# First loads of the dense part on ScalarE's queue, and a dense part with contiguous sums, two result banks and weights loaded last

## What was changed

The loads of chunk 0's sums and of the first two pieces of `cw1` are issued by ScalarE instead of SyncE, under the same waits. In the dense part VectorE copies each chunk's sums, in 4 pieces, from the loaded layout (sample, column) to `s_cols` (column, sample), from which TensorE reads contiguous 128-wide columns; a buffer of loaded sums is free when its copies are done. `ps_z1` and `z1_b` have two buffers, the transposes of a chunk come behind the first piece of the next one, the transposes of the first layer's sums behind chunk 1, and their half of the first dense layer ahead of the last chunk's transposes. The weights of the dense layers are the last loads on SyncE's queue. The loops over chunks are unrolled.

```diff
--- before.py
+++ after.py
@@ -116,12 +116,12 @@
         dense_layers(nc, dense_t, cw1, w1, b1, w2, b2, w3, scr_s, scr_z, s_out, z0_st, ident, reused, first_in, y)
 
 
-def load_sums(sp, dst, scr_s, c, signal):
-
-    sp.dma_start(dst[0:GT * K], scr_s[c, 0:GT].rearrange("t x b g -> (t x) b g")).then_inc(signal, 16)
+def load_sums(eng, dst, scr_s, c, signal):
+
+    eng.dma_start(dst[0:GT * K], scr_s[c, 0:GT].rearrange("t x b g -> (t x) b g")).then_inc(signal, 16)
     for t in range(GT):
         r = GT * K + F8 * t
-        sp.dma_start(dst[r:r + F8], scr_s[c, GT + t, 0:F8]).then_inc(signal, 16)
+        eng.dma_start(dst[r:r + F8], scr_s[c, GT + t, 0:F8]).then_inc(signal, 16)
 
 
 def first_operands(reused):
@@ -405,31 +405,13 @@
                 if part is not None:
                     store_prepared(*next_half(c, h), part)
 
-            def first_loads(t):
-
-                s_rows, *pieces = first_operands(reused)
-                if t == STEPS - 1:
-
-                    sp.wait_ge(xt_ps, B // Q * TG + 1)
-                    sp.wait_ge(prep_seq, 2 * CH * KPREP + 1 + KPREP)
-                    load_sums(sp, s_rows, scr_s, 0, first_in[0])
-
-                    sp.wait_ge(main_done, B // Q * TG + 1)
-                    sp.wait_ge(split_seq, B // Q * KPL + 1)
-                    sp.wait_ge(z0_ps, B // Q + 1)
-                    sp.dma_start(pieces[0], cw1[:, 0:PIECE]).then_inc(first_in[1], 16)
-                if t == STEPS:
-
-                    sp.wait_ge(phi_ready, B // Q * NPAIR + 1)
-                    sp.dma_start(pieces[1], cw1[:, PIECE:2 * PIECE]).then_inc(first_in[2], 16)
-
             blank_half(0)
             sp.wait_ge(image_out, 16)
             for part in range(SEG):
                 store_prepared(0, 0, part)
             blank_half(1)
             sp.wait_ge(image_out, 2 * 16)
-            pipeline(sp, tick, first_loads)
+            pipeline(sp, tick)
             sp.wait_ge(z0_out, 16 * Q * (2 * CH - 1) + 1)
 
 
@@ -755,7 +737,25 @@
                 if on(c, m):
                     spread(m, 3)
 
-            pipeline(act, tick)
+            def first_loads(t):
+
+                s_rows, *pieces = first_operands(reused)
+                if t == STEPS - 1:
+
+                    act.wait_ge(xt_ps, B // Q * TG + 1)
+                    act.wait_ge(prep_seq, 2 * CH * KPREP + 1 + KPREP)
+                    load_sums(act, s_rows, scr_s, 0, first_in[0])
+
+                    act.wait_ge(main_done, B // Q * TG + 1)
+                    act.wait_ge(split_seq, B // Q * KPL + 1)
+                    act.wait_ge(z0_ps, B // Q + 1)
+                    act.dma_start(pieces[0], cw1[:, 0:PIECE]).then_inc(first_in[1], 16)
+                if t == STEPS:
+
+                    act.wait_ge(phi_ready, B // Q * NPAIR + 1)
+                    act.dma_start(pieces[1], cw1[:, PIECE:2 * PIECE]).then_inc(first_in[2], 16)
+
+            pipeline(act, tick, first_loads)
 
 
         @block.tensor
@@ -946,29 +946,33 @@
 
         s_first, *cw1_pieces = first_operands(reused)
         n_first = len(cw1_pieces)
+        n_pieces = (GP + PIECE - 1) // PIECE
         cw1_pieces += [sb(f"cw1_piece{g // PIECE}", [R1, min(PIECE, GP - g), J]) for g in range(n_first * PIECE, GP, PIECE)]
         s_rows = [s_first, sb("s_rows1", [R1, P, GP])]
+        s_cols = sb("s_cols", [R1, GP, P])
         w1_sb = sb("w1_sb", [P, 4, H1])
         w2_sb = sb("w2_sb", [P, n1, H2])
         w3_sb = sb("w3_sb", [P, n2])
         b1_sb = sb("b1_sb", [P, n1])
         b2_sb = sb("b2_sb", [P, n2])
-        z1_b = sb("z1_b", [P, J])
+        z1_b = sb("z1_b", [P, 2, J])
         z0_b = sb("z0_b", [P, CH, J])
         z0_t = sb("z0_t", [P, 2, B])
         z1_t = sb("z1_t", [P, 2, B])
         h1 = sb("h1", [P, n1, B])
-        h2 = sb("h2", [P, n2, B])
+        h2 = z0_t
         y_sb = sb("y_sb", [1, B])
-        ps_z1 = psum("ps_z1")
+        ps_z1 = [psum(f"ps_z1_{i}") for i in range(2)]
         ps_t = psum("ps_t")
         ps_h = [psum(f"ps_h{i}") for i in range(4)]
 
-        z_rows = [(0, z0_t, 0, P), (1, z0_t, 1, J - P), (2, z1_t, 0, P), (3, z1_t, 1, J - P + DD)]
+        z0_rows = [(0, 0, P), (1, 1, J - P)]
+        z1_rows = [(2, 0, P), (3, 1, J - P + DD)]
         cw1_in = first_in[1:] + [sem(f"cw1_in{i}") for i in range(n_first, len(cw1_pieces))]
         srow_in = [first_in[0], sem("srow_in1")]
         weights_in = sem("weights_in")
-        z1_ps = sem("z1_ps")
+        s_turned = sem("s_turned")
+        piece_done = sem("piece_done")
         z1_sb = sem("z1_sb")
         z1t_ps = sem("z1t_ps")
         z1t_sb = sem("z1t_sb")
@@ -988,11 +992,6 @@
                 w = min(PIECE, GP - g)
                 sp.dma_start(cw1_pieces[g // PIECE][:], cw1[:, g:g + w]).then_inc(cw1_in[g // PIECE], 16)
             load_sums(sp, s_rows[1], scr_s, 1, srow_in[1])
-            for i, r0, rows in ((0, 0, P), (1, P, J - P), (2, J, P), (3, J + P, J - P + DD)):
-                sp.dma_start(w1_sb[0:rows, i], w1[r0:r0 + rows]).then_inc(weights_in, 16)
-            for dst, src in ((w2_sb, w2), (w3_sb, w3), (b1_sb, b1), (b2_sb, b2)):
-                sp.dma_start(dst[:], src).then_inc(weights_in, 16)
-            sp.dma_start(z1_t[J - P:J - P + DD, 1], dense_t).then_inc(weights_in, 16)
             for i in range(Q):
                 sp.dma_start(scr_z[:, CH * STEPS - SEG:, ZW * i:ZW * i + ZW], z0_st[K * i:K * i + Q, 1]).then_inc(z0_last, 16)
             sp.wait_ge(z0_last, 16 * Q)
@@ -1000,11 +999,16 @@
                 sp.dma_start(z0_b[K * q:K * q + K], scr_z[q].rearrange("(c s) j -> s c j", c=CH)).then_inc(z0_in, 16)
             for c in range(2, CH):
 
-                sp.wait_ge(z1_ps, c - 1)
+                sp.wait_ge(s_turned, (c - 1) * n_pieces)
                 if c == CH - 1:
 
                     sp.wait_ge(s_out, CH * STEPS * SOUT + 1)
                 load_sums(sp, s_rows[c % 2], scr_s, c, srow_in[c % 2])
+            for i, r0, rows in ((0, 0, P), (1, P, J - P), (2, J, P), (3, J + P, J - P + DD)):
+                sp.dma_start(w1_sb[0:rows, i], w1[r0:r0 + rows]).then_inc(weights_in, 16)
+            sp.dma_start(z1_t[J - P:J - P + DD, 1], dense_t).then_inc(weights_in, 16)
+            for dst, src in ((w2_sb, w2), (w3_sb, w3), (b1_sb, b1), (b2_sb, b2)):
+                sp.dma_start(dst[:], src).then_inc(weights_in, 16)
             sp.wait_ge(h_sb, n1 + n2 + 1)
             sp.dma_start(y, y_sb[:]).then_inc(y_out, 16)
             sp.wait_ge(y_out, 16)
@@ -1012,41 +1016,45 @@
         @block.tensor
         def _(pe):
 
-            pe.sem_inc(z1t_ps, 1)
-
             def turn(c):
 
-                pe.wait_ge(z1_sb, c + 2)
-                pe.wait_ge(z1t_sb, c + 1)
+                pe.wait_ge(z1_sb, c + 1)
+                if c:
+                    pe.wait_ge(z1t_sb, c)
                 for h, j0, w in ZC:
-                    mm = nc.tensor.transpose(ps_t[0:w, h * P:h * P + P], z1_b[:, j0:j0 + w], ident[:])
+                    mm = nc.tensor.transpose(ps_t[0:w, h * P:h * P + P], z1_b[:, c % 2, j0:j0 + w], ident[:])
                 mm.then_inc(z1t_ps, 1)
 
-            with pe.Fori(0, CH // 2) as pair:
-                for i in range(2):
-                    c = pair * 2 + i
-                    pe.wait_ge(srow_in[i], pair * (16 * S_LOADS) + 16 * S_LOADS)
-
-                    pe.wait_ge(z1_sb, c + 1)
-                    for g in range(GP):
-                        if g % PIECE == 0:
-                            pe.wait_ge(cw1_in[g // PIECE], 16)
-                        mm = nc.tensor.matmul(ps_z1[:, 0:J], s_rows[i][:, :, g], cw1_pieces[g // PIECE][:, g % PIECE, :],
+            for c in range(CH):
+                if c >= 2:
+
+                    pe.wait_ge(z1_sb, c - 1)
+                for n in range(n_pieces):
+                    if c == 0:
+                        pe.wait_ge(cw1_in[n], 16)
+                    pe.wait_ge(s_turned, c * n_pieces + n + 1)
+                    for g in range(n * PIECE, min(GP, n * PIECE + PIECE)):
+                        mm = nc.tensor.matmul(ps_z1[c % 2][:, 0:J], s_cols[:, g, :], cw1_pieces[n][:, g - n * PIECE, :],
                                               start=(g == 0), stop=(g == GP - 1))
-                    mm.then_inc(z1_ps, 1)
-                    turn(c)
-            pe.wait_ge(z0_in, 16 * Q)
-            for h, j0, w in ZC:
-                for c in range(CH):
-                    mm = nc.tensor.transpose(ps_h[h][0:w, c * P:c * P + P], z0_b[:, c, j0:j0 + w], ident[:])
-                mm.then_inc(z0t_ps, 1)
+                    mm.then_inc(piece_done, 1)
+                    if n == 0 and c:
+                        turn(c - 1)
+                if c == 1:
+                    pe.wait_ge(z0_in, 16 * Q)
+                    for h, j0, w in ZC:
+                        for i in range(CH):
+                            mm = nc.tensor.transpose(ps_h[h][0:w, i * P:i * P + P], z0_b[:, i, j0:j0 + w], ident[:])
+                        mm.then_inc(z0t_ps, 1)
```

(59 more changed lines are left out.)

## What the kernel has to compute

```python
def cin(inputs, params):                       # inputs: B x 40 x 32
    res, outs = inputs, []
    for wq, wk, wv, cw in params:              # two layers, 200 outputs each
        phi = einsum('bfk,bgk->bkfg', inputs * wk, res * wq)
        alpha = softmax(phi, axis=2)
        x = alpha * transpose(inputs * wv, (0, 2, 1))[:, :, :, None]
        out = einsum('bkc,cj->bjk', x.reshape(B, K, -1), cw[0])
        outs.append(out)
        res = out
    return concatenate(outs, axis=1).sum(axis=-1)      # B x 400
h = concatenate([cin(e, params), dense_ctx], axis=1)   # B x 416
h = maximum(h @ W_top1 + b_top1, 0.0)                  # 512
h = maximum(h @ W_top2 + b_top2, 0.0)                  # 256
y = h @ W_top3
```

## The kernel as it stood

| what | before |
|---|---|
| median of 3 runs | 2799.69 us (2798.38 to 2805.77) |
| profiled execution, its own time | 2819.37 us |
| span of its profile | 2817.3 us |
| TensorE busy | 2566.9 us, 91% |
| VectorE, ScalarE, GpSimd busy | 2114.9 (75%), 1814.9 (64%), 1948.7 us (69%) |
| L620 on VectorE, 128x2000 f32 | mean 2219 ns |
| 2541 to 2553 us | DMA share 1.01, 224 GB/s, granted clock 0.93 |
| 2553 to 2593 us | TensorE busy 0.53 us, granted clock 0.54, DMA share 0.83, 124 GB/s |
| 2593 to 2631 us | last steps of the pipeline, TensorE busy 18.94 us |
| 2631 to 2681 us | dense part, chunk 0 and wait for chunk 1: TensorE busy 34.62 us, 166 GB/s |
| 2720 to 2790 us | dense part, chunks 2 and 3: TensorE busy 68.62 us, DMA share 0.26 |

### Its profile

The page is one execution under the profiler, slowest core; times in us unless marked ns, Lnnn a source line. Parts: engine busy times, 40 slices in busy tenths (PEclk is TensorE's granted clock), DMA queues, the critical chain, the costliest instruction groups (busy, mean ns, idle before and its releaser), DMA issues. The chain is left out here.

```text
span 2817.3 us, 86706 instructions
## 1 busy us (share of the span) xinstructions
PE 2566.9 (91%) x32220; PEld 1884.6 (67%) x32220; DVE 2114.9 (75%) x1564; ACT 1814.9 (64%) x4246; POOL 1948.7 (69%) x1489
## 2 busy tenths in 40 slices
PE   0499999999999999999999999999999999993689
PEld 0367777777777767766767777667777777761587
DVE  2488898888888888887888888878888888872100
ACT  0277777777777777776777777767777777772001
POOL 6799877777989866677989767678998677640000
PEclk9899999999999999999999999999999999996799
DMA  4867766766677666666677666666776667668770
GB/s 121 118 157 167 176 167 163 169 170 168 157 174 172 164 161 174 165 159 163 166 163 173 158 165 171 161 157 168 167 165 172 170 159 170 169 166 145 144 135 0
DMA packets 888063, 444.41 MB, mean 158 GB/s; under 512 B 601940, under 2 KB 884644, under 8 KB 886357
## 3 DMA queue, kind: packets, MB, share of 16 engines
q1 hardware_dynamic: 881077, 435.33, 64.3%
q0 software_dynamic: 6560, 3.39, 1.3%
HBM read 242.74 MB, written 206.65 MB: 160 GB/s over the span
## 5 line engine op out<-in xcount | busy, mean ns | idle before, releaser
L620 DVE TENSOR_TENSOR ex<-ex,ps_r 128x2000 f32<-128x2000 f32 x512 | 1114.9, 2219 | 216.6 <-ACT ps_r L698 214.0
L678 ACT ACTIVATE ex<-ps_phi 128x400 f32<-128x400 f32 x2560 | 1134.0, 519 | 104.1 <-PE ps_phi L795 103.4
L795 PE MATMUL ps_phi<-t_rows,reused 128*128 128x200 bf16 x5120 | 649.1, 255 | 68.9 <-ACT ex L678 43.7
L858 PE MATMUL ps_o<-reused,xt 128*128 128x200 f32 x3328 | 674.2, 342 | 0.0
L806 PE MATMUL ps_z<-ex,zsel 128*32 128x200 f32 x10240 | 646.9, 342 | 0.2 <-ACT ex L678 0.2
L507 POOL TENSOR_TENSOR reused<-reused 128x1600 f32<-128x1600 f32 x128 | 464.7, 3630 | 250.1 <-DVE reused L650 249.2
L795 PEld LDWEIGHTS ps_phi<-t_rows,reused 128*128 128x128 bf16 x5120 | 455.1, 122 | 269.6 <-ACT ex L678 172.9
L858 PEld LDWEIGHTS ps_o<-reused,xt 128*128 128x128 f32 x3328 | 554.1, 193 | 2.2
L687 ACT COPY xt<-ps_phi 128x384 f32<-128x384 f32 (+2 forms) x512 | 246.5, 481 | 284.2 <-PE ps_phi L848 281.9
L824 PE MATMUL ps_s<-ex,vst 128*32 128x200 f32 x8192 | 403.2, 338 | 25.3 <-DVE ex L620 24.8
L848 PE MATMUL ps_phi<-ident,reused 128*128 128x128 f32 (+1 forms) x1664 | 292.9, 290 | 128.6 <-POOL reused L507 116.6
(11 more groups left out here) (71 smaller groups left out, 1745.0 us busy)
## 6 DMA issues: line engine op xcount, KB each, us to landing
scr_r<-rz SPq DMA_DIRECT2D x128, 800.0 KB, 4.5
r_rows<-scr_r SPq DMA_DIRECT2D x256, 400.0 KB
t_rows<-scr_t SPq DMA_DIRECT2D x128, 400.0 KB, 4.2
reused<-scr_d SPq DMA_DIRECT2D x512, 80.0 KB
scr_t<-t_split SPq DMA_DIRECT2D x256, 150.0 KB
scr_s<-s_st SPq DMA_DIRECT2D x512, 50.2 KB
scr_t<-t_split SPq DMA_DIRECT2D x128, 100.0 KB
scr_d<-in_blank SPq DMA_DIRECT2D x2, 5280.0 KB, 23.5
```

The lines of the kernel that those rows point to most:

```text
L620: nc.vector.tensor_tensor(e, e, ps_r[qh][:, 0:2 * G].unsqueeze(1).to_broadcast([P, FG, 2 * G]), ALU.mult).then_inc(norm_done, 1)
L678: nc.scalar.activation(ex[par][:, j, 2 * qh:2 * qh + 2, :].rearrange("p q g -> p (q g)"), slot("p", p)[:, 0:2 * G], ACT.Exp).then_inc(ex_r ...
L795: mm = nc.tensor.matmul(slot("p", p)[:, i * G:i * G + G], a_diag[par][:, q * KH + kh, fg:KL * F:FG], t_rows[par][:, q * KH + kh, :], start ...
L858: mm = nc.tensor.matmul(ps_o[:, 0:J], xt[:, g, i * P:i * P + P], cw0_sb[:, ct, :], start=(ct == 0), stop=(ct == CT - 1))
```

## Timing with the edit

Change in run time: -0.75%.

The changed kernel took 2780.41 us (median, 2778.57 to 2785.80, 4 runs) against 2802.72 us (2798.38 to 2805.77, 4 runs): a ratio of 0.9925, 95% interval [0.9903, 0.9947], or 22 us less. Run again on another chip its ratio was 0.9932 [0.9914, 0.9949].

A forecast was written before the change was run, and what follows sets the result against it. The prediction took the kernel's unoverlapped end, the last two batch steps and then the dense part, to be set by transfers and TensorE. Its terms, 18 + 10 + 14 + 6 = 48 us, led from 2799.7 to 2752 us; range 2732 to 2778.

The forecast's parts named there:

- shorter stop in the last full step: Last full pipeline step: large loads on their own queue no longer precede the small store; half of ScalarE's 40.4 us stop, 18 us.
- third load of sums earlier: Dense part: with the weights last on SyncE's queue, the third load goes out some 10 us earlier; 10 us.
- faster matmuls: Dense part: contiguous weight columns bring a matmul instruction from 247 to 195 ns; 7 us in each of the last two chunks.
- fourth load nearer: Dense part: a buffer is free after the copy instead of the matmuls, so the fourth load follows the third closely; 6 us.
- The rival on the slow side: Strided copies cost four times the estimate, 39 us a chunk, while shared DMA engines keep the stop: about 2812 us; chance 0.03.

## Looking back

### Why the direction was right and the size twice too large

The forecast was 48 us less, as 18 (shorter stop in the last full step), 10 (third load of sums earlier), 14 (faster matmuls) and 6 (fourth load nearer), and its range, 2732 to 2778 us, ended just below the measured 2780.4; 22 us came. In the profiles, 1.5 us of the gain lie ahead of the dense part and 21.6 in it: 12.7 from contiguous weights, 6.9 from the order of the loads, 2.0 not isolated. The dense part is counted from its first load to the store of y.

**The main cause of the measured gain** is that TensorE reads its weights from contiguous columns. With the copies taken out and the strided read put back, the dense part took 175.5 us instead of 162.8, so 12.7 of the 21.6 us that the dense part became shorter (184.4 to 162.8) are that; the whole kernel then had a ratio of 0.9959 to the kernel before instead of 0.9925. A weight load of 128 columns with a stride of 268 B took 345 ns, a contiguous one 190 ns, and since weight loads had kept TensorE busy for 67.8 of the 70 us from 2720 to 2790 us, a matmul instruction went from 247 to 171 ns (5.99 us + 16.92 us for 134). The Trainium skill, page "SBUF — State Buffer", section "Door 1: The DMA port swizzle", says that each access that crosses to another 16-byte line of SBUF pays a penalty; the direction agrees, and the factor here is 1.8. The forecast had 195 ns and 14 us for this, so this term was about right.

**The order of the loads** gave 6.9 us: with the weights put ahead again the dense part took 169.7 us. The forecast said 10 us. The third load of sums went out 7.3 us earlier (56.5 us after the first load of the dense part before, 49.2 after), not 10, because it is gated by a small store of the last first-layer sums which stands behind the second load of sums on the same queue. The store took 43.6 us from issue to landing and was through 0.8 us after that load (2661.05 and 2660.24 us). A kernel with this store ahead of the load wasn't run. So the 19.4 us that SyncE's queue had spent on the biases came back only in part. The remaining 2 us of the dense part (two result banks, transposes moved) weren't isolated.

**The step that failed: half of the 40 us stop in the last full step, 18 us.** It was to go because the large loads no longer stand ahead of the small store in one queue, the store of the reciprocals for whose read-back ScalarE waits. It stayed: ScalarE waited 40.4 us before, 39.5 after (37.5 to 39.5 in four profiles), and 40.45 with the loads put back on SyncE's queue, so the queue was worth at most 1 to 3 us of the wait; and that kernel's ratio of 0.9917 isn't to be told from the changed one's 0.9925 and 0.9932.

What holds the store is the loads' long rows on the engines that it shares with them. Both queues run on the same 16 DMA engines (91.4% and 6.0% of their time in one stretch), and while the long rows lasted the store got few bytes: from 2529 to 2559 us its queue moved 208 packets beside 184 of the loads' (39 with 0.03 MB beside 33 with 0.51 MB from 2547 to 2553), and 840 beside 96 in the 15 us behind. The store has 1,024 rows of 800 B, the loads ahead of it 240 of up to 34,304 B: with about equal counts the loads run out first, and most of the store moves only then. This was tested by the length of the rows alone: with rows of 2,144 and 3,400 B, same bytes, same queues, the store landed in 27.4 us instead of 44.8, ScalarE's wait for the spread fell to 19.6 us, and the kernel took 2767.4 us, ratio 0.9888, although ScalarE stood still for 13.4 us while it issued the ten loads. With these short rows on SyncE's queue, the store issued behind them all, the wait was 38.4 us. That the queues "still share" the engines had been said in the forecast; the step from there to "half" was a guess without a row behind it.

One part of the stop stays open. The DMA engines moved 243 GB/s from 2529 to 2535 us but only 92 from 2547 to 2553, with a DMA share of 1.00 there, when mostly rows of the first piece of `cw1` moved. By the packets a row of 13,600 B then took as long as one of 34,304 B before it (an estimate: 91.4% of 16 x 6 us over 33 rows is 2.7 us, 95.7% over 37 rows from 2535 to 2541 us is 2.5). It was so with everything on SyncE's queue too (73 GB/s from 2563 to 2569 us before the change), while the second piece, of the same size, landed in 10.1 us. Why isn't shown, and a kernel without the first piece's load at this place wasn't run.

**The 6 us for a fourth load that comes nearer were never there.** In the chain before, chunk 3's matmuls follow chunk 2's after 0.8 us (2753.79 to 2754.60), so the fourth load was already in time.

**The faster matmuls gave less in chunk 2 than in chunk 3.** A chunk took 33.1 us for its 134 instructions; at 171 ns it takes 22.9, 10 us less where the forecast had 7. Chunk 2 didn't get all of that, by what comes with its wait. VectorE's first copy stands exposed: 3.9 us, estimated at 2.4. And the granted clock was 0.70 in the chunk's first 8.5 us, behind 10.9 us without work, against 1.00 in chunk 3 (0.70 is a mean of the two levels, 0.50 and 1.00): the same 34 instructions took 8.52 and 5.99 us.

```profile
2701.60:2710.10 8.50, 8.48 (x36) 8.46 (x37) 8.50 (x3) 0.00 (x0) 0.00 (x0) 0.70 0.94 211
2727.40:2733.40 6.00, 6.00 (x36) 5.97 (x37) 6.00 (x2) 0.56 (x3) 0.00 (x0) 1.00 0.01 3
```

(Stretch, its length, busy us of TensorE, weight loads, VectorE, ScalarE, GpSimd, then granted clock, DMA share, GB/s.) The gain in chunks 2 and 3 together, from the landing of the third load to the store of y, is 96.1 less 78.9, or 17.2 us. With strided weights put back 12.7 were lost over the whole dense part; that kernel doesn't wait for the third load, while in the changed one faster matmuls ran into the transfers: TensorE is idle for 21.7 us before chunk 1 and for 10.9 before chunk 2.

**The rival on the slow side** (copies of four times the estimate while the stop stays) came by half: the stop stayed, but a piece took 3.9 us, 1.6 times the estimate, 13.6 us a chunk, under TensorE's 23.

### What to carry to other kernels

Here a second DMA queue didn't protect a small, urgent transfer from a large one whose rows were up to 43 times longer (34,304 B beside 800 B). Compare the number and the length of the rows on both queues before counting on a second queue, and try shorter rows, with an eye on what their issue costs. Read matmul weights with unit stride where weight loads set the pace; here the copy on an idle VectorE paid for itself. And when a wait is taken off a chain, ask which wait stands right behind it: here the third load of sums was held by a store that stood behind the second.

### What the runs showed of the hardware

- VectorE's copy of 120x2176 f32 (17 columns) took 3.97 us, that of 120x2048 (16 columns, same strides) 2.02 us: 1.82 against 0.99 ns an element. The Trainium skill, page "VectorE: DVE Perf Modes", section "Mode 2×_2P — use both read ports for one tensor", wants the outermost dimension even, or odd and the same for source and destination; the source here has 17 columns outermost, the destination is one contiguous run. That agrees with the two times; pieces of an even number of columns weren't tried.
- A load of sums runs at two speeds. In the changed kernel, these are stretches while the 96 rows of the second load were among what moved, and while the last 16 of the 24 rows in the three loads of 8 rows behind them did (columns as above; the last 3.5 us of the second stretch are those of the small store):

```profile
2630.00:2643.00 13.00, 12.47 (x74) 12.16 (x72) 0.00 (x0) 0.33 (x1) 0.00 (x0) 1.00 1.02 220
...
2647.00:2660.50 13.50, 0.00 (x0) 0.00 (x0) 0.26 (x1) 0.00 (x0) 0.00 (x0) 0.50 0.36 44
```

  220 GB/s against 44 GB/s, or about 55 without the small store's 3.5 us: the last fifth of the rows took from about 2643 to 2657 us, some 14 us, of a load that landed 45.7 us after its issue (2614.56 to 2660.24). The Trainium skill, page "DMA: Bandwidth & Descriptors", section "Why a DMA increments its semaphore by 16 and not by 1", lets a load of 8 rows use 8 engines; the DMA share of 0.36 agrees with fewer than half at work. Spreading these rows over all engines wasn't tried.
- A DMA issue isn't free for the engine that makes it: ten loads in short rows took ScalarE 14.4 us to issue, and it did nothing else for 13.4 us; five loads of the same bytes in long rows took 2.4 us.
